# Blocked scan: earlier flag and maximum, and saved sums added to the second sweep

## The edit

TensorE no longer builds the second sweep (k = 1) from `Apart` and the old rows' weighted part (four groups of matmuls ahead of the wait for the first sweep's weights). It adds one identity matmul of the saved sums of the first sweep behind each weighted part. ScalarE and VectorE take these copies right after the first sweep, at the end of the block before; since the sweeps of the current block may still use the other copy, there are two buffers, chosen by parity. The matmul that sums the flag stands ahead of the scores of the old rows, and the register loads of the flag stand ahead of the first sweep's operations on all three engines. VectorE takes the maximum for the next but one block at the end of a block, and at the start of the next only increments `win_max`, on which GpSimd waits.

```diff
+        Asb_a = [sb(f"Asb_a{i}", [P, AB]) for i in range(2)]
+        Asb_b = [sb("Asb_b", [P, GX + 1]), hot[2][:, 0:GX + 1]]
...
             def sweeps(n, p, prep):                      # TensorE
-                const_a(1, Apart)
-                const_b(1, Apart)
-                weigh_a(1, Eold[1][:], R[slot], False, False)
-                weigh_b(1, Eold[1][:], R[slot], False, False)
                 for k in range(1, FIXED):
                     if k == 1:
                         pe.wait_ge(x_first, c)
                         pe.wait_ge(e_first, c)
-                        weigh_a(1, Efirst[:], Xfirst)
-                        weigh_b(1, Efirst[:], Xfirst)
-                        pe.wait_ge(a_kept, nb)
-                        pe.wait_ge(b_kept, nb)
+                        weigh_a(1, Efirst[:], Xfirst, True, False)
+                        pe.wait_ge(a_kept, c)
+                        mm(ps_na1[:, 0:AB], ident, Asb_a[p][:], start=False).then_inc(a_psum, 1)
+                        weigh_b(1, Efirst[:], Xfirst, True, False)
+                        pe.wait_ge(b_kept, c)
+                        mm(ps_nb1[:, 0:GX + 1], ident, Asb_b[p][:], start=False).then_inc(b_psum, 1)
...
             def next_start(n, p, prep, c):
                 if prep:
                     pe.wait_ge(apart_ready, n)
                     first_const()
+                flag_sum(c)
+                if prep:
                     old1_scores(n, 1 - p, c + 1)
-                flag_sum(c)
                 if scanned(n + 2):
                     prep_window(n + 1, p)
+                load_flag(c)
...
                 next_start(n, p, prep, c)
                 values(n - 1, 1 - p, 1)
                 if prep:
                     first_sweep(p, c + 1)
-                pe.reg_mov(left, PAIRS)
-                load_flag(c)
...
             def first_weights(c, slot):                  # ScalarE
...
+                act.copy(Asb_a[slot][:], ps_na0[:, 0:AB]).then_inc(a_kept, 1)
...
-                act.wait_ge(first_recip, checks(act, n, extra))
-                act.copy(Asb[:, AG:AG + AB], ps_na0[:, 0:AB]).then_inc(a_kept, 1)
...
                     old1_weights(checks(act, n, extra) + 1)
-                    first_weights(checks(act, n, extra) + 1)
                 act.reg_mov(left, PAIRS)
                 load_flag(checks(act, n, extra))
+                if prep:
+                    first_weights(checks(act, n, extra) + 1, 1 - p)
...
             def first_rows(c, slot):                     # VectorE
...
+                v.tensor_copy(Asb_b[slot][:], ps_nb0[:, 0:GX + 1]).then_inc(b_kept, 1)
...
             def prep_max(nb, c):
                 v.wait_ge(win_scored, c)
-                v.tensor_reduce(mx, ps_win_scores, AX.X, ALU.max).then_inc(win_max, 1)
+                v.tensor_reduce(mx, ps_win_scores, AX.X, ALU.max).then_inc(max_got, 1)
+
+            def max_out(c):
+                v.wait_ge(max_got, c)
+                v.sem_inc(win_max, 1)
...
+            def next_rows(n, p, prep, c):
+                flag_out(c)
+                if prep:
+                    old1_rows(p, c + 1)
+                load_flag(c)
+                if scanned(n + 2):
+                    prep_max(n + 1, c + 2)
+                if prep:
+                    first_rows(c + 1, 1 - p)
...
             def scan_block(n, p):
-                v.tensor_copy(Asb[:, AB:ALEN], ps_nb0[:, 0:GX + 1]).then_inc(b_kept, 1)
                 if prep:
-                    prep_max(n, checks(v, n, extra) + 1)
+                    max_out(checks(v, n, extra) + 1)
...
                 compare(c, p)
-                if prep:
-                    old1_rows(p, c + 1)
-                flag_out(c)
-                if prep:
-                    first_rows(c + 1)
                 v.reg_mov(left, PAIRS)
-                load_flag(c)
+                next_rows(n, p, prep, c)
```

More of the change, by code:

```diff
@@ L150, in build @@
         Apart = sb("Apart", [P, ALEN])
-        Asb = sb("Asb", [P, ALEN])
         Eold = [sb(f"Eold{i}", [P, P]) for i in range(2)]
@@ L224, in build @@
             sem(s) for s in ("dif_ready", "dmax_got", "dmax_ready", "flag_psum", "flag_ready"))
+        max_got = sem("max_got")
         ct_psum, ct_ready, c_saved = sem("ct_psum"), sem("ct_ready"), sem("c_saved")
@@ L611, in const_a @@
             def const_a(k, part):
-                mm(ps_na[k % 2][:, 0:AB], ident, part[:, AG:AG + AB], stop=False)
+                mm(ps_na[k % 2][:, 0:AB], ident, part, stop=False)
             def const_b(k, part):
-                mm(ps_nb[k % 2][:, 0:GX + 1], ident, part[:, AB:ALEN], stop=False)
+                mm(ps_nb[k % 2][:, 0:GX + 1], ident, part, stop=False)
             def prep_window(nb, q):
@@ L675, in first_const @@
             def first_const():
-                const_a(0, Apart)
-                const_b(0, Apart)
+                const_a(0, Apart[:, AG:AG + AB])
+                const_b(0, Apart[:, AB:ALEN])
             def turn_coefs(p, t):
@@ L694, in sweeps @@
                 te = pe.snap(extra) + (n - 2) * LATER_E
-                slot = 1 - p
-                const_a(1, Apart)
-                const_b(1, Apart)
-                weigh_a(1, Eold[1][:], R[slot], False, False)
-                weigh_b(1, Eold[1][:], R[slot], False, False)
                 for k in range(1, FIXED):
@@ L715, in sweeps @@
                         if k + 1 < FULL:
-                            const_a(k + 1, Asb)
-                        const_b(k + 1, Asb)
+                            const_a(k + 1, Asb_a[p][:])
+                        const_b(k + 1, Asb_b[p][:])
                     if k == 1 and prep:
@@ L752, in scan_block @@
                     turn_rows(n - 3)
+                pe.reg_mov(left, PAIRS)
                 next_start(n, p, prep, c)
@@ L762, in scan_block @@
                     c1 = checks(pe, n, extra)
-                    const_a(1, Asb)
+                    const_a(1, Asb_a[p][:])
                     weigh_a(1, Ein[0][:], X[0])
@@ L767, in scan_block @@
                         pe.wait_ge(e_first, c1 + 1)
-                    const_a(0, Asb)
-                    const_b(0, Asb)
+                        pe.wait_ge(a_kept, c1 + 1)
+                        pe.wait_ge(b_kept, c1 + 1)
+                    const_a(0, Asb_a[p][:])
+                    const_b(0, Asb_b[p][:])
                     pe.wait_ge(x_again, pe.snap(extra) // 2 + 1)
@@ L773, in scan_block @@
                     weigh_b(0, Ein[1][:], R[p])
-                    const_b(1, Asb)
+                    const_b(1, Asb_b[p][:])
                     pe.wait_ge(x_done, t1 + 2)
@@ L976, in weights, with first_weights @@
                                ).then_inc(e_done, 1)
-            def first_weights(c):
+            def first_weights(c, slot):
                 act.wait_ge(first_recip, c)
@@ L1032, in _ @@
             old1_weights(1)
-            first_weights(1)
+            first_weights(1, 0)
             for n in range(2, 4):
@@ L1177, in old1_rows, with first_rows @@
                 v.tensor_copy(R[slot][:, W:GX], ps_old1n).then_inc(r1_ready, 1)
-            def first_rows(c):
+            def first_rows(c, slot):
                 v.wait_ge(first_a, c)
@@ L1267, in _ @@
             prep_max(1, 1)
+            max_out(1)
             prep_shift(1, 0)
             old1_rows(1, 1)
-            first_rows(1)
+            prep_max(2, 2)
+            first_rows(1, 0)
             for n in range(2, 4):
```

## The computation

```python
def step(buf, q_i):
    ki = jnp.concatenate([buf, jnp.zeros((B, 1, D), feature.dtype)], axis=1)
    scores = jnp.einsum('bwd,d->bw', q_i[:, None, :] * ki, w2_w) + w2_b[0]
    alpha = jax.nn.softmax(scores, axis=1)
    v_i = jnp.einsum('bwd,bw->bd', ki, alpha)
    new_buf = jnp.concatenate([buf[:, 1:, :], v_i[:, None, :]], axis=1)
    return (new_buf, v_i)
...
y = jnp.tanh(v_local) * feature + feature
return _layer_norm(y, ln_g, ln_b)
...
x = _layernorm(x + attention(x), axis=-1)
x = _layernorm(x + moe_ffn(x), axis=-1)     # 8 experts, top 2, H = 1024
```

## Baseline

| | |
|---|---|
| time, median of 3 runs | 2090.19 us (2089.02 to 2090.45) |
| profiled execution | 2101.76 us, span 2099.9 us |
| mean granted TensorE clock over the span | 0.906 |
| busy: PE / DVE / ACT / POOL | 1636.2 / 1053.4 / 647.4 / 738.4 us |
| 124 to 985 us (scan): length, PE / DVE / ACT / POOL busy | 861.0, 734.18 / 412.34 / 277.61 / 349.79 us |

### Its profile

One profiled execution on the slowest core, in us unless ns is written; L12 is line 12 of the kernel. 1 busy time (PEld: TensorE's weight loads), 2 busy tenths in 40 slices (PEclk: granted clock), 3 DMA queues, 4 the chain that ended last, 5 costly groups with the idle time before them and its releaser, 6 DMA issues.

```text
span 2099.9 us, 39879 instructions
## 1 busy us (share of the span) xinstructions
PE 1636.2 (78%) x11971; PEld 1366.3 (65%) x11971; DVE 1053.4 (50%) x3167; ACT 647.4 (31%) x1571; POOL 738.4 (35%) x1170
## 2 busy tenths in 40 slices
PE   5589888888888888887397999999999999990000
PEld 4477777777777777775256878787878888880000
DVE  2233444444444444444694554545455445545665
ACT  2422233333333333333003443444443434430000
POOL 1122344444444444445005231313223231106876
PEclk9876999999999899998598999999999999995555
DMA  5410000000000000000001121221212121106444
GB/s 133 126 37 1 10 10 10 10 10 10 10 10 10 10 10 10 10 10 11 10 2 48 46 86 43 80 70 61 82 41 81 51 91 41 41 21 190 124 133 123
DMA packets 81657, 100.40 MB, mean 48 GB/s; under 512 B 16985, under 2 KB 71074, under 8 KB 81442
## 3 DMA queue, kind: packets, MB, share of 16 engines
q1 hardware_dynamic: 69282, 65.75, 10.0%
q0 software_dynamic: 12288, 33.57, 5.5%
HBM read 65.74 MB, written 33.56 MB: 47 GB/s over the span
## 4 chain that ended last, share of the span: by engine, by line
PE 65%; issue 13%; POOL 10%; DVE 7%; ACT 2%; DVEq 2%; DMA 1%; ACTq 0%; POOLq 0%; SPq 0%
PE bank L510 62%; POOL wbuf L488 5%; ACT h_high L1072 1%; DVE h_low L1408 1%; POOL shift_b L407 1%; POOL Dn L409 1%; PE bank L579 1%; PE bank L681 1%; DVEq L1193 1%; POOL col L405 1%; DVE w_low L1396 1%; PE bank L860 1%; ACT arena L922 1%; DVE col L1198 1%; DVE Asb L1210 1%
## 5 line engine op out<-in xcount | busy, mean ns | idle before, releaser
L510 PE MATMUL bank<-w_both,h_high 128*128 128x512 f32 x1024 | 371.4, 404 | 26.2 <-DVE h_low L1408 14.0
L1077 ACT ACTIVATE arena<-bank,b1T 128x512 f32<-128x512 f32 x256 | 176.6, 690 | 547.1 <-PE bank L510 547.1
L463 POOL DMA_INDIRECT stage<-x_rows,slot_token x128 | 138.2, 1080 | 516.7 <-PE bank L860 386.2
L1408 DVE TENSOR_TENSOR h_low<-arena,h_high 128x512 fp32r<-128x512 f32 x256 | 198.0, 785 | 233.9 <-ACT h_high L1072 233.7
L510 PE MATMUL bank<-w_both,h_low 128*128 128x256 f32 x1024 | 290.1, 283 | 0.0
L510 PEld LDWEIGHTS bank<-w_both,h_high 128*128 128x128 f32 x1024 | 195.7, 191 | 76.1 <-DVE h_low L1408 19.1
L510 PE MATMUL bank<-dT_high,w_high 128*128 128x512 f32 x512 | 200.6, 392 | 5.6 <-POOL w_both L456 3.4
L510 PE MATMUL bank<-dT_high,w_low 128*128 128x512 f32 x512 | 200.6, 392 | 0.0
L510 PE MATMUL bank<-dT_low,w_high 128*128 128x512 f32 x512 | 200.3, 391 | 0.0
L510 PEld LDWEIGHTS bank<-w_both,h_low 128*128 128x128 f32 x1024 | 197.2, 193 | 0.0
L974 ACT ACTIVATE Ein<-bank,col 128x128 f32<-128x128 f32 x260 | 95.7, 368 | 301.4 <-DVE col L1158 297.4
(11 more groups left out here) (178 smaller groups left out, 2996.3 us busy)
## 6 DMA issues: line engine op xcount, KB each, us to landing
wbuf<-in_L_ffn_w SPq DMA_DIRECT2D x16, 1024.0 KB, 8.0
expert_out<-orow SPq DMA_DIRECT2D x32, 512.0 KB, 2.9
stage<-in_L_attn_feature SPq DMA_DIRECT2D x64, 128.0 KB, 2.5
x_rows<-xs SPq DMA_DIRECT2D x16, 512.0 KB
out<-stage SPq DMA_DIRECT2D x64, 128.0 KB, 2.6
xs<-x_rows SPq DMA_DIRECT2D x8, 512.0 KB, 8.2
stage<-x_rows,slot_token POOLq DMA_INDIRECT x128, 2.8
wbuf<-expert_out,slot_get POOLq DMA_INDIRECT x128, 2.9
```

The source lines that it names most:

```text
L463: pool.indirect_dma_start(stage[j % 2][:, t, :], None, x1d, bass.IndirectOffsetOnAxis(ap=slot_token[:, n:n + 1], axis=0), bounds_check=NT ...
L510: return pe.matmul(o, l, r, start=start, stop=stop, **kw)
L1077: act.activation(h_raw[:, m, :], ps_h[m % len(ps_h)][:], ACT.Relu, bias=b1T[:, bass.ds(e, 1), m:m + 1].rearrange("p o m -> p (o m)")).then ...
L1408: v.tensor_tensor(h_low[:, m, :], h_raw[:, m, :], h_high[:, m, :].bitcast(F32), ALU.subtract).then_inc(h_ready, 1)
```

## A guess before measuring

A chain through VectorE and GpSimd, not the sweeps' matmuls, bounds the scan between blocks. Shortening it by 0.7 to 0.9 us, less a 0.2 to 0.5 us later first sweep, saves 24 us over 61 blocks: 2066 us, range 2046 to 2084.

## Timing with the edit

Change in run time: +1.9%.

The kernel became slower: 2164.11 us median (2123.33 to 2193.14) against 2090.32 us (2089.02 to 2095.92) before; the ratio of comparable runs is 1.019, 95% interval 1.0152 to 1.0228. The four executions took 2123.33 us at a mean granted clock of 0.888, 2140.57 us at 0.875, 2187.65 us at 0.841 and 2193.14 us at 0.835: all are slower than before, and the lower the clock, the longer the time. The forecast of 2066 us missed in size and in sign.

What follows compares the result with a forecast made beforehand.

Steps and rivals of the forecast that it cites:

- The four dropped groups lie in TensorE's wait for GpSimd and so give little: Second sweep on TensorE: dropping its four groups of matmuls gains little, as they fill a wait; no size given.
- The clock adds uncertainty: TensorE's clock in mid-scan: stretches like the one of 27 us at 0.68 may come more or less often.
- Copy, maximum and flag load leave the chain, 0.7 to 0.9 us a block: VectorE's chain between blocks: copy and maximum leave (0.55 us less about 0.05), flag load too (0.44 less 0.05 to 0.26).
- The first sweep starts 0.2 to 0.5 us later: TensorE at block start: flag load and hold, up to 0.44 us, ahead of the values delay all behind them.
- Net 0.4 us a block: Whole scan: shorter VectorE chain less the later first sweep, about 0.4 us in 61 blocks, 24 us.
- Slower, about 2100 us, if the load exposes itself: TensorE's load exposes itself and the values, 0.44 + 0.35 us, against 0.7 gained: 0.15 us or more per block; slower: 0.06.

## Afterwards

### Why the prediction was wrong

**The main cause.** The change takes wide matmuls out of the first 3.9 us of each block, and TensorE's clock, which had stayed at 2.4 GHz through nearly all of the middle of the scan, falls to 1.2 GHz again and again. From 260 to 900 us of the profiled execution (2187.65 us) the granted clock was 0.81 instead of 0.99, that is, 243 us at half clock instead of 17. Its blocks there took 14.73 us on average, against 13.09 us where the clock stayed up: 1.64 us a block, which would be 100 us in 61 such blocks. In the fastest execution (2123.33 us) the clock lost less: its mean over the whole execution was 0.888, against 0.841 in the profiled one and 0.906 in that of the kernel before. Two parts of the change work together: four groups of matmuls (constants and old part of the second sweep, 0.9 us) are gone, and what follows is pushed back by the flag sum and the flag load. With the four groups back in, the kernel took 2084.76 us; with the flag load put back behind the first sweep, 2069.88 us; both undone, 2062.28 us; none undone, 1.9% more than the 2090 us of before. That it is the clock and not the order of the waits is shown by the changed kernel with two groups of useless matmuls in the 0.56 us in which TensorE waits ahead of the second sweep: they leave the start of the second sweep where it was (3.58 us into the block) and the blocks at the full clock as long as they were (13.09 us), and bring 2083.84 us and a clock of 0.98.

The Trainium skill, "TensorE: Matmul & The Clock Gate", Part 1: The HAM clock gate, says that the halved clock is the default state and that activity releases it; the trace agrees, with two levels only (0.50 and 1.00) and a loss that added work took back (mid-scan clock 0.81, then 0.98). The Trainium skill, "TensorE: Matmul & The Clock Gate", A second HAM failure mode: psum-queue depth-cycling, describes short idle times between groups of matmuls that make the clock swing between its two levels; here the changed kernel had such idle times, 0.56 us ahead of the second sweep in every block and 0.63 us more in every fourth. Their length does not decide: the kernel before was idle for 0.76 us behind the first sweep in every other block, then worked on through the four groups without a gap, and kept its clock.

**"The four dropped groups lie in TensorE's wait for GpSimd and so give little": the step that failed.** That dropping them saved no time was true: with the four groups back in the changed kernel, four blocks in a row at the full clock took 12.51 + 13.25 + 13.11 + 13.25 = 52.12 us, against 52.35 us without them. That they cost nothing to remove was not: they were wide matmuls in the stretch ahead of the place where the clock now falls. With the second sweep alone changed in the kernel before, the groups gone and all else in its place, the kernel took 2306.37 us, 10% more, at a mid-scan clock of 0.65: TensorE was idle for 0.94 us behind the first sweep, did one group, and was idle for another 0.38 us until a copy was made, where before it was idle for 0.76 us and then worked without a gap.

**"The clock adds uncertainty": seen, and sized wrongly.** I had taken the one slow stretch in mid-scan (0.68 in 27 us) as noise that a change might shift either way, inside a range of 2046 to 2084 us. In the profiled execution the clock then took 1.64 us a block in mid-scan. Whether that stretch was a sign of it is not shown: the clock fell there at 724.1 us, 8.6 us into its block, and not at the place where the changed kernel loses it.

**"Copy, maximum and flag load leave the chain, 0.7 to 0.9 us a block": right.** From the start of the first sweep to GpSimd's start it took 508.78 - 505.87 = 2.91 us (a block that ends a turn of the loop) and 521.80 - 519.37 = 2.43 us (the other) before, mean 2.67. At the full clock it took 857.80 - 856.15 = 1.65 us and 870.95 - 868.78 = 2.17 us after, mean 1.91: 0.76 us less.

**"The first sweep starts 0.2 to 0.5 us later": right at its edge, with the wrong reason for half of it.** It started 0.51 us later (2.34 instead of 1.83 us into the block). With TensorE's flag load put back behind the first sweep it was still 2.11: the load costs 0.23 us, and the other 0.28 us come from the flag sum, which now stands ahead of the old rows' scores and, with its wait for VectorE, holds them back. I had counted its move as free.

**"Net 0.4 us a block": too much, even at the full clock.** What was left out is the flag load in every fourth block. It normally takes 0.30 us; while the finished rows are stored it took 0.90 to 0.93 us, and now that it stands ahead of the first sweep nothing hides it. The changed kernel, the load's durations (min/median/max, ns) and the stretch ahead of the values in such a block:

```profile
L665 PEldq TENSOR_LOAD <-flag x68: 298/303/928, 125.2 to 1072.4; - x68
...
289.64 0.32 PE L512 MATMUL bank<-Ct,sblk 64*32 64x64 f32 x8
...
290.58 0.42 PE L512 MATMUL bank<-init,Ct 64*32 64x128 f32 x8 [0.63 <-issue]
```

Four blocks in a row, from the starts of the coefficients' transposes at the full clock, took 12.92 + 13.49 + 12.95 + 13.49 = 52.85 us before and 12.62 + 13.25 + 13.23 + 13.25 = 52.35 us with the useless matmuls in the gap. That is 0.12 us a block, 8 us in all, and fits the 2083.84 us measured. The changed kernel's own blocks at the full clock are as long (12.62, 13.23 and 13.25 us). With the flag load put back they took 12.40 + 12.87 + 12.65 + 12.86 = 50.78 us, 0.52 us a block, and without either part of the change on TensorE 50.87 us: at the full clock the new second sweep gains nothing. So the forecast's 2066 us was in the region of what the change brings without its two parts on TensorE (2062.28 us); the change as made could reach 2084 us at best, and the clock then took far more than that.

**"Slower, about 2100 us, if the load exposes itself": right in sign, wrong in mechanism.** It was priced as time on the chain. The load's own time was covered by the gain on VectorE; what it did was to push wide matmuls out of the stretch ahead of the fall, and with it put back alone the clock stayed up in most blocks (2069.88 us).

**What stays open.** Blocks with the same instructions at the same distances sometimes kept the clock (the block of the changed kernel at 853.81 us, 3.32 us busy in its first 3.9 us) and sometimes lost it (the one at 335.73 us, 3.33 us busy). The runs show where in a block it falls and which work prevents it, but not what decides among equal blocks, nor why the clock stays down for 23.9 us after some falls and comes back soon after most. As many useless matmuls as were dropped, placed later in the block in the wait for GpSimd, made the falls rarer (clock 0.95) and still left 2137.52 us, 0.14 us a block from the added work and 0.62 us from the clock; why they help at all is open. The flag sum's move, which holds the first sweep back by 0.28 us, was not undone by itself.

### What to carry to other kernels

Before taking matmuls out of a wait of TensorE, look at the granted clock around that wait: matmuls that are off the critical path may be what holds the clock. Judge such a change piece by piece, with the granted clock beside the time: here undoing either of two pieces brought the clock back, and one of them alone, made in the kernel before, cost 10%. Check also whose wait an idle time is; the engine that a row names may have been done long before. A register load on TensorE's queue belongs behind the work that others wait for, above all where it can coincide with a large store.

### What the runs showed of the hardware

- Busy share does not foretell the clock. In their first 3.9 us a block of before with 3.15 us of busy TensorE (45 matmuls) kept 1.00, and one of after with 3.30 us (41, more of them narrow) fell to 0.50.
- Useless matmuls can make a kernel faster: two groups, 0.45 us in each block, turned a loss of 1.9% into a gain of 0.4% (0.2 to 0.6%).
- Few long stretches make most of the loss: of the changed kernel's 27 falls between 260 and 900 us, seven led to 23.9 us at half clock each, 167 of 243 us in all.
- In the changed kernel, a register load from on-chip memory of 0.30 us took 0.90 to 0.93 us on TensorE's queue while a 512 KB store kept the DMA engines busy; from 250 us on, no load without a transfer beside it took over 0.31 us.
